# A four-layer conditioned network: gates that no longer wait for the absolute sums, one product for all sums, the splits of the extra units ahead of their activations, and the first sorted weights on ScalarE's queue

## What was changed

- `gate` waits for the biased input (`c2_sum`) in place of the absolute sums. Its product with the matrix of ones, 8 columns wide and made 16 times, goes; one product of 128 columns (`gate_sums`) behind the last gate takes its place, and `absum` keeps all 16 tiles.
- In the last step of layer 1 one gate moves forward, and both tiles of the dense group get their input product (`cond2`) one behind the other, ahead of the adapter's product; VectorE adds their biases one behind the other as well.
- At the start of layer 2 the last two inputs and the last four gates stand in one row behind the whole of the first dense input product. Its two halves change their banks, so that the first half of pass 1 waits for the activation of the second half of pass 0. `gate_top` stands one chunk earlier in pass 1.
- The weights of pass 3, the first sorted one, are loaded by ScalarE's queue; SyncE no longer waits for the table of experts ahead of the first gather.
- For the extra passes 15 and 16, `unit_hi` and `unit_lo` of the next unit stand ahead of the activations of the pass, where they stood behind them.

```diff
         def gate(pe, n):
...
-            pe.wait_ge(abs_done, n + 1)
+            pe.wait_ge(c2_sum, n + 1)
             for c in range(C):
-                pe.matmul(ps[6][:, LOGITS + 4 * n:LOGITS + 4 * n + E2], gate_cond(n)[:, c * P:(c + 1) * P], gate_raw[:, c, :],
-                          start=(c == 0), stop=(c == C - 1))
-            pe.matmul(ps[6][:, ABS + 2 * TB * n:ABS + 2 * TB * (n + 1)], ones[:, :],
-                      absum[:, n % GT, :, :].rearrange("p k b -> p (k b)"), start=True, stop=True).then_inc(gate_mm, 1)
+                mm = pe.matmul(ps[6][:, LOGITS + 4 * n:LOGITS + 4 * n + E2], gate_cond(n)[:, c * P:(c + 1) * P],
+                               gate_raw[:, c, :], start=(c == 0), stop=(c == C - 1))
+            mm.then_inc(gate_mm, 1)
+
+        def gate_sums(pe):
+
+            pe.wait_ge(abs_done, 2 * GROUPS)
+            pe.matmul(ps[6][:, ABS:ABS + 2 * TB * TILES], ones[:, :], absum[:, :, :, :].rearrange("p n k b -> p (n k b)"),
+                      start=True, stop=True).then_inc(sums_mm, 1)
...
         def pre_bank(p, k):
-            return ps[0 if (p, k) == (0, 1) else SIDE[k]]
+            return ps[SIDE[k] if p else (0, SIDE[0])[k]]
...
                 if fs[0] % 2 == 0:
-                    pe.wait_ge(act_f, 2 * p + k + 1)
-                if p == 0 and k == 0:
+                    pe.wait_ge(act_f, FIRST + 2 if (p, k) == (1, 0) else 2 * p + k + 1)
+                if p == 0 and k == 1:
                     pe.wait_ge(x_new, 4 * GROUPS - 1 + FIRST)
...
-        def load_w1(sp, p):
+        def load_w1(eng, p):
...
             for q in range(1, UNITS + 1):
-                if q == 1:
-                    sp.wait_ge(table_done, 1)
-                    sp.wait_ge(w1_out, 16 * (GROUPS - 2))
-                if q < UNITS:
+                if 1 < q < UNITS:
                     load_w1(sp, first_pass(q))
                 batches = batch_values(slot_of(q, 0))
                 gather_cond(sp, q, batches)
@@ step1 of TensorE, for the last group (not n1)
                     l1_main(pe, G, 1, EARLY)
                     if not n1:
-                        cond2(pe, n)
+                        gate(pe, n - 1)
                     l1_turn(pe, G, 0)
                     l1_main(pe, G, 1, MIDDLE)
                     if n >= 0:
-                        cond2(pe, n if n1 else n + 1)
+                        cond2(pe, n)
+                    if not n1:
+                        cond2(pe, n + 1)
                     l1_adapt(pe, G, 0)
...
                     l1_main(pe, G, 1, LATE)
                     if not n1:
-                        gate(pe, n - 1)
                         return
@@ route of TensorE
                     l1_adapt(pe, last, 1)
-                    cond2(pe, GT * SORTED)
-                    gate(pe, GT * DENSE)
-                    cond2(pe, GT * SORTED + 1)
                     expert_in(pe, 0, (3,))
-                    for n in range(GT * DENSE + 1, 2 * GROUPS):
+                    for tt in range(GT):
+                        cond2(pe, GT * SORTED + tt)
+                    for n in range(GT * DENSE, 2 * GROUPS):
                         gate(pe, n)
-                    expert_in(pe, 1)
+                    gate_sums(pe)
+                    expert_in(pe, 1, (0, 1, 2))
                     gate_top(pe)
+                    expert_in(pe, 1, (3,))
                     expert_out(pe, 0, None, (0,))
@@ route of ScalarE
+                    act.wait_ge(table_done, 1)
+                    act.wait_ge(w1_out, 16 * (GROUPS - 2))
+                    load_w1(act, E2)
                     expert_act(act, 2, [(2, None)])
-                    act.wait_ge(table_done, 1)
...
                     for p in range(E2, PASSES):
+                        q = unit_of(p)
+                        if SORTED <= q < UNITS:
+                            for tt in range(GT):
+                                unit_hi(act, q + 1, tt)
...
                         expert_act(act, p, slots_of(p))
-                        if p == first_pass(unit_of(p)) and unit_of(p) < UNITS:
+                        if p == first_pass(q) and q < SORTED:
                             for tt in range(GT):
-                                unit_hi(act, unit_of(p) + 1, tt)
+                                unit_hi(act, q + 1, tt)
@@ step1 of VectorE
                         if n1:
                             cond_sum(dve, n1, tt)
-                        elif tt == 0:
-                            gate_cond_sum(dve, m)
                         else:
                             gate_abs(dve, m - 1)
...
+                        elif not n1 and tt == 0:
+                            for k in range(GT):
+                                gate_cond_sum(dve, m + k)
                         elif not n1:
-                            gate_abs(dve, m - 1 if tt == 0 else m)
+                            gate_abs(dve, m)
                         add_out(dve, G, tt)
-                        if not n1 and tt == 0:
-                            gate_cond_sum(dve, m + 1)
@@ route of GpSimd
+                        q = unit_of(p)
+                        if SORTED <= q < UNITS:
+                            for tt in range(GT):
+                                unit_lo(pool, q + 1, tt)
                         for k in range(2):
                             pool.wait_ge(act_hi, 2 * p + k + 1)
...
-                        if p == E2 - 1 or q and p == first_pass(q) and q < UNITS:
+                        if p == E2 - 1 or q and p == first_pass(q) and q < SORTED:
```

More of the change, by code:

```diff
@@ L232, in build @@
         sc = sb("sparsemax_scalars", [P, GT, 4])
-        absum = sb("abs_sums", [P, GT, 2, TB])
+        absum = sb("abs_sums", [P, TILES, 2, TB])
         coef = sb("coef", [P, TILES, E2])
@@ L307, in build @@
             sem("cond_gate_sum"), sem("coef_done"), sem("order_done"), sem("table_done"), sem("order_new"))
-        coef_new = sem("coef_new")
+        coef_new, sums_mm = sem("coef_new"), sem("gate_sums_mm")
         ones_set, zeroed = sem("ones_set"), sem("zeroed")
@@ L516, in expert_in @@
                 if fs[0] % 2 == 0:
-                    pe.wait_ge(act_f, 2 * p + k + 1)
-                if p == 0 and k == 0:
+                    pe.wait_ge(act_f, FIRST + 2 if (p, k) == (1, 0) else 2 * p + k + 1)
+                if p == 0 and k == 1:
                     pe.wait_ge(x_new, 4 * GROUPS - 1 + FIRST)
-                    order_of = products(0, (0,)) + products(0, (1,)) + products(1, (0, 1))
+                if p == 0 and fs[0] == 0:
+                    order_of = products(0, (0,)) + products(0, (1,)) + [n for f in fs[1:] for n in products(f, (0, 1))]
                 else:
@@ L630, in expert_act @@
                     act.wait_ge(gate_mm, GT * SORTED)
+                    act.wait_ge(abs_done, GT * SORTED)
                 act.wait_ge(act_f, n + FIRST)
@@ L675, in gate_cond_sum @@
                 dve.wait_ge(gate_mm, n - 1)
+                dve.wait_ge(abs_done, n - 1)
                 dve.wait_ge(c2_copy, n - 1)
@@ L684, in gate_abs @@
             dve.wait_ge(c2_sum, n + 1)
-            if n >= GT:
-                dve.wait_ge(gate_mm, n - 1)
             v = gate_cond(n).rearrange(by_batch, b=TB, c=C)
             for k, (lo, hi) in enumerate(((0, VIS), (VIS, S))):
-                r = dve.tensor_reduce(absum[:, n % GT, k, :], v[:, :, :, lo:hi], AX.XY, ALU.add,
+                r = dve.tensor_reduce(absum[:, n, k, :], v[:, :, :, lo:hi], AX.XY, ALU.add,
                                       apply_absolute_value=True)
@@ L772, in gate_scores @@
             dve.wait_ge(gate_mm, 2 * GROUPS)
+            dve.wait_ge(sums_mm, 1)
             sums = ps[6][:, ABS:ABS + 2 * TB * TILES].rearrange("p (n k b) -> p n k b", n=TILES, k=2)
@@ L984, in store_w1 @@
                          w1[:, e, :, c, :].bitcast(F32)).then_inc(w1_out, 16)
-        def load_w1(sp, p):
[L988 to L991, removed]
+        def load_w1(eng, p):
+            e = eng.value_load(table[0:1, expert_at(p):expert_at(p) + 1], min_val=0, max_val=E2 - 1)
+            eng.wait_ge(pre_mm, 2 * (p - E2) + 2)
+            eng.dma_start(w1[:, p % E2].rearrange("p h c d -> p (h c d)").bitcast(F32),
+                          w1_d[bass.ds(e, 1)].rearrange("a p n -> (a p) n")).then_inc(w1_in[p % E2], 16)
         def gather_cond(sp, q, batches):
@@ L1043, in route_sync @@
                       .then_inc(coef_out, 16)
+                    sp.wait_ge(table_done, 1)
+                    sp.wait_ge(w1_out, 16 * (GROUPS - 2))
                     load_w1(sp, E2 + 1)
@@ L1795, in route @@
                                 .then_inc(act_lo, 1)
-                        q = unit_of(p)
-                        if p == E2 - 1 or q and p == first_pass(q) and q < UNITS:
+                        if p == E2 - 1 or q and p == first_pass(q) and q < SORTED:
                             for tt in range(GT):
```

## What the kernel has to compute

```python
# layer 1: base product + router (sparsemax) over 8 low-rank adapters
# layer 2: cond = per-batch 32x32 mix of x with a bias; then
def _L2_ffn_ref(h, gate_w, gate_b, w1, b1, w2, b2):
    text_strength = jnp.mean(jnp.abs(h[:, vision_len:, :]), axis=(1, 2), keepdims=True)
    vision_strength = jnp.mean(jnp.abs(h[:, :vision_len, :]), axis=(1, 2), keepdims=True)
    modality_ratio = text_strength / (vision_strength + 1e-08)
    router_input = jnp.concatenate([h, broadcast(modality_ratio)], axis=-1)
    gate_scores = jax.nn.softmax(router_input @ gate_w + gate_b, axis=-1)
    top_val, top_idx = jax.lax.top_k(gate_scores, 2)          # of 3 experts
    top_val = top_val / (jnp.sum(top_val, axis=-1, keepdims=True) + 1e-08)
    pre = jnp.einsum('bsd,edf->ebsf', h, w1) + b1[:, None, None, :]
    act = jnp.stack([jnp.tanh(pre[0]), gelu(pre[1]), silu(pre[2])])
    expert_out = jnp.einsum('ebsf,efd->ebsd', act, w2) + b2[:, None, None, :]
    for i in range(2):
        j = top_idx[:, 0, i]                                   # by a batch's token 0
        moe_out = moe_out + top_val[..., i:i + 1] * expert_out[j, batch_idx]
    return moe_out
# x: 64 batches x 32 rows x 512; 16 tiles of 128 rows (4 batches each), 8 groups of 2 tiles
```

## Where the time went without the edit

| | |
|---|---|
| time, median of 3 (lowest to highest) | 535.39 us (531.17 to 536.42) |
| profiled execution, its own time | 535.47 us |
| its span | 533.6 us |
| mean granted TensorE clock | 0.952 |
| TensorE busy | 499.1 us (94%) |
| VectorE / ScalarE / GpSimd busy | 262.5 / 209.1 / 219.2 us |
| share of TensorE in the chain that ended last | 84% |
| layer 1 / layer 2 / layer 3 | about 97 to 213 / 213 to 466 / 466 to 534 us |

### Profiler output for the unedited kernel

One profiled execution on the slowest core, in us unless ns is written; L12 is line 12 of the kernel. 1 busy time (PEld: TensorE's weight loads), 2 busy tenths in 40 slices (PEclk: granted clock), 3 DMA queues, 4 the chain that ended last, 5 costly groups with the idle time before them and its releaser, 6 DMA issues.

```text
span 533.6 us, 10004 instructions
## 1 busy us (share of the span) xinstructions
PE 499.1 (94%) x3122; PEld 451.6 (85%) x3122; DVE 262.5 (49%) x653; ACT 209.1 (39%) x380; POOL 219.2 (41%) x165
## 2 busy tenths in 40 slices
PE   8979999999999999999699999999996959999992
PEld 7658898899999998998688899988995859888882
DVE  2875655577667776565113243436454132734331
ACT  2521213243233322262338646565457537433300
POOL 3344656644444333231234342434523131676670
PEclk9887999999999999979799999999998879999997
DMA  7976573315666562155868888676450750022323
GB/s 285 244 257 218 160 249 115 108 49 170 217 217 204 199 216 65 41 181 194 205 227 300 264 259 323 219 248 235 154 200 1 273 187 20 14 57 72 81 67 105
DMA packets 55475, 92.06 MB, mean 173 GB/s; under 512 B 17432, under 2 KB 38552, under 8 KB 53352
## 3 DMA queue, kind: packets, MB, share of 16 engines
q1 hardware_dynamic: 54256, 88.02, 52.0%
q10 hardware_dynamic: 1168, 3.42, 1.9%
HBM read 72.74 MB, written 18.95 MB: 172 GB/s over the span
## 4 chain that ended last, share of the span: by engine, by line
PE 84%; issue 4%; DVE 3%; ACT 2%; DMA 2%; POOL 1%; SPq 1%; ACTq 1%; DVEq 0%
PE bank L526 20%; PE bank L544 16%; PE bank L408 16%; PE bank L420 11%; PE bank L377 5%; PE bank L370 5%; PE bank L474 3%; PE bank L464 3%; PE bank L435 2%; DMA windows<-in_windows 2%; ACT act_f L620 2%; PE bank L1231 1%; POOL cond_lo L905 1%; DVE mix_kernels_split L1168 1%; DMA cond_f<-c_scratch 1%
## 5 line engine op out<-in xcount | busy, mean ns | idle before, releaser
L526 PE MATMUL bank<-cond_hi,w_rows 128*128 128x256 f32 x608 | 117.8, 295 | 1.7 <-issue 1.7
L1793 POOL TENSOR_TENSOR act_lo<-act_f,act_hi 128x512 fp32r<-128x512 f32 x38 | 51.3, 1350 | 148.9 <-ACT act_hi L632 148.9
L526 PE MATMUL bank<-cond_lo,w_rows 128*128 128x256 f32 x304 | 90.1, 298 | 16.1 <-issue 11.6
L526 PEld LDWEIGHTS bank<-cond_hi,w_rows 128*128 128x128 f32 x608 | 100.7, 203 | 2.4 <-issue 1.7
L888 POOL TENSOR_TENSOR cond_lo<-cond_f,cond_hi 128x512 fp32r<-128x512 f32 x48 | 71.5, 1491 | 69.4 <-ACT cond_hi L552 65.8
L544 PE MATMUL bank<-w_rows,act_hi 128*128 (+1 forms) x304 | 95.8, 396 | 0.0
L900 POOL TENSOR_TENSOR x_rows<-x_rows,ffn_bias 128x512 f32<-128x512 f32 (+1 forms) x48 | 65.1, 1357 | 62.3 <-DVE act_f L756 55.2
L620 ACT ACTIVATE act_f<-bank,small 128x256 f32 (+1 forms) x148 | 60.6, 472 | 76.4 <-PE bank L526 75.3
L726 DVE SCALAR_TENSOR_TENSOR x_rows<-bank,coef_pass,x_rows 128x512 f32<-128x512 f32 (+1 forms) x32 | 24.0, 751 | 110.6 <-PE bank L544 108.0
L526 PEld LDWEIGHTS bank<-cond_lo,w_rows 128*128 128x128 f32 x304 | 61.3, 203 | 18.2 <-issue 17.2
L552 ACT ACTIVATE cond_hi<-cond_f 128x512 fp32r<-128x512 f32 x48 | 30.1, 627 | 92.1 <-DVE cond_f L660 48.8
(11 more groups left out here) (188 smaller groups left out, 674.5 us busy)
## 6 DMA issues: line engine op xcount, KB each, us to landing
w_rows<-w_scratch SPq DMA_DIRECT2D x16, 2048.0 KB, 7.9
windows<-in_windows SPq DMA_DIRECT2D x12, 512.0 KB, 6.0
stage<-in_w SPq DMA_DIRECT2D x12, 512.0 KB, 4.5
w_scratch<-w_rows SPq DMA_DIRECT2D x6, 1024.0 KB, 5.4
cond_f<-c_scratch SPq DMA_DIRECT2D x72, 64.0 KB, 3.4
x_rows<-in_x SPq DMA_DIRECT2D x8, 512.0 KB, 7.2
x_rows<-x_scratch SPq DMA_DIRECT2D x56, 64.4 KB, 2.0
x_scratch<-x_rows SPq DMA_DIRECT2D x7, 512.0 KB, 6.1
```

What stands on the lines that cost most here:

```text
L526: mm = pe.matmul(pre_bank(p, k)[:, (f % 2) * GR:(f % 2 + 1) * GR], (w1h, w1l)[a][:, p % E2, c, f * P:(f + 1) * P], (ch, cl)[w][q % 2][:, c ...
L1793: pool.tensor_tensor(al[p % 2][:, 2 * k:2 * k + 2, :], af[:, 2 * k:2 * k + 2, :], ah[p % 2][:, 2 * k:2 * k + 2, :].bitcast(F32), ALU.subtr ...
```

## Forecast, written ahead of the run

The prediction took TensorE, busy 94% of the span, to bound the kernel. It summed 535.4 - 14 (extra passes) - 5 (first sorted pass) - 3 (layer 1) = 513.4 us, predicting 513 us, range 506 to 523 us.

## Measured

The kernel now needs 4.4% less time.

| | before | after |
|---|---|---|
| median (lowest to highest), 4 runs each | 535.17 us (531.17 to 536.42) | 510.75 us (508.19 to 513.28) |
| ratio, 95% interval | | 0.956 (0.949 to 0.962) |
| profiled execution, time / span | 535.47 / 533.6 us | 512.20 / 510.4 us |
| mean granted TensorE clock | 0.952 | 0.972 |
| TensorE busy | 499.1 us (94%) | 492.2 us (96%) |

A forecast was written before the change was run, and what follows sets the result against it.

The forecast's parts named there:

- the order of the splits in the two extra passes: Extra passes of layer 2: with splits ahead of the activations, inputs are ready before TensorE asks; 14 of 15.9 us surplus saved.
- The fear that ScalarE had little slack: Extra passes: the gather must land before the splits and ScalarE has little slack, so 14 us was counted, not 15.9.
- The hole at the first sorted pass: First sorted product, layer 2: the hole of about 4 us nearly closes and half of 2.8 us of clock returns; 5 us.
- Layer 1: Layer 1: fifteen products with the matrix of ones go, 0.2 us each; 3 us less 0.3 for the wide one.
- the row of gates: Start of layer 2: neutral; sums come about 1 us earlier, but pass 1 awaits the second activation of pass 0.

## Looking back

### Why the prediction was right, and where it was not

**The main cause is the order of the splits in the two extra passes.** The forecast gave this part 14 of 22 us, and 24.4 us were measured. Before, ScalarE first did all activations of a pass (three functions on each of two halves, with table loads between them), and only then could it and GpSimd make the high and low halves of the next unit's gathered input (the split), so TensorE stood for nearly 6 us twice and ran its next products at a lower clock. With the splits ahead, the stretch from pass 15 to pass 18 fell from 49.7 to 34.3 us: 15.4 us, of which 11.3 us were idle time of TensorE and 4.1 us the lower clock (busy 38.1 against 34.0 us for the same products, at 0.86 and 1.00 of full speed). With this order alone undone in the changed kernel the stretch took 50.3 us and the kernel 524.4 us; with it alone put into the kernel before, 34.1 us and 519.4 us, beside 531.2 us for the kernel before in the same set of runs. The fear that ScalarE had little slack was borne out but cheap: it reached the activations of pass 15 late by its wait for the gather, and TensorE stood 0.3 us for it.

**The hole at the first sorted pass: forecast 5 us, got 1.1 us at most. This step failed.** The forecast let the hole of about 4 us nearly close and gave back half of the 2.8 us that the lower clock cost the product behind it. TensorE stood 4.4 us before and 4.4 us after, and the product took 8.08 us in place of 8.54 us. The whole stretch from the start of pass 1 to the end of that product fell from 39.2 to 38.1 us, which is no more than it varies by among kernels with the same transfers (37.0, 38.1 and 39.0 us). It was argued that the gather would no longer stand behind the 2 MB of weights, since they move to ScalarE's queue, and that gate_top one chunk earlier would bring the gather forward. The second half came true: counted from the start of pass 1, the gather was issued at 16.8 us in place of 20.8 us, and VectorE's wait for gate_top fell from 2.83 to 0.43 us. The first half did not. The weights themselves were asked for only 1.1 us earlier (16.5 us after the start of pass 1 in place of 17.6 us), as they wait for the order too. The gather's 0.5 MB and the weights' 2 MB ran side by side, and the gather took 5.7 to 8.1 us to land where it had taken 2.7 to 4.5 us. ScalarE could split the first tile after 26.6 us in place of 26.4 us. With the weights issued behind the gather, its transfers landed in 1.7 to 3.3 us, but then TensorE waited 4.8 us for the weights and began its product after 30.6 us, as before the change (30.8 us).

So neither order of the two helped. What fits all these runs is that the hole is set by 2.5 MB that can only be asked for once the order is known, whichever part goes first: from the first of these requests to the split of the second tile the core's transfers moved 2.6 MB before (9.7 us at 273 GB/s) and 2.7 MB after (11.4 us at 236 GB/s). That is argued and not shown, as no run took bytes out. With the weights put back on the old queue the stretch took 38.7 us, against 37.0, 38.1 and 39.0 us in three kernels that have them on ScalarE's, and the product began 31.4 us after pass 1 against 29.8 to 30.9 us; the move of the queue is worth about 1 us at most. The Trainium skill bears on this in "DMA: Bandwidth & Descriptors", section "Issuing engines are not separate DMA queues": transfers of all issuing engines run on the same 16 engines and interleave, and a second issuing engine saves only the time of issue. The traces here agree: a transfer of the gather landed in 7.2 us (median) beside the weights on the other queue, and in 1.8 us ahead of them.

**Layer 1: forecast 3 us with the row of gates, got 5.2 us in layer 1 and 0.2 us in the row.** The products with the matrix of ones were sized rightly at 0.2 us (a row of one shows 0.37 us, but it overlaps its neighbours, and 0.23 us of it stand in the chain of waits; 12 of the 16 stand in layer 1, 2.8 us). What was missed is a wait: every second gate stood for VectorE's absolute sums, which its logits do not read, five of them 0.25 us and the last 0.17 us, 1.4 us more. With the sums per tile put back into the changed kernel, layer 1 took 4.65 us more, and 1.05 us stood in the chain for such a gate where it is 0.79 us now. The 0.5 us between that and 5.2 us may be the new order of the last step of layer 1; this was not run by itself. That the row of the last gates at the start of layer 2 would be neutral was right: 13.7 us before, 13.4 us after.

**Not foreseen: 1.4 us in the steady sorted passes.** An input product of 48 matmuls took 5.76 us before and 5.63 us after, at a granted clock of 1.00 in both. It was 5.63 or 5.64 us in the four variants of the changed kernel, and 5.76 us in the kernel before with only the order of the splits. So it goes with the rest of the change, though none of its lines stands in these passes. Which of them does it is open. One candidate is the place of the weights in memory: the tile of the absolute sums grew by 448 bytes per partition (16 tiles of sums in place of 2), in the changed kernel and in all four of its variants, and the first-layer weights that the input product reads are allocated behind it, so their address can have moved. The output product, whose weights are allocated ahead of that tile, took 5.60 us before and 5.59 us after. No run moved the weights alone.

**The sum.** In the two profiled executions the stretches give 15.4 + 5.2 + 0.2 + 1.1 + 1.4 = 23.3 us by the parts of layers 1 and 2. Ahead of them layer 0 ran 2.6 us longer, and behind pass 18 the end came 2.4 us sooner, in code that is the same; over seven such profiles layer 0 alone ran from 92.0 to 97.8 us. The forecast of 513 us came within 2.3 us, but in part by luck, because two misses cancelled: 4 us too much at the first sorted pass, 5 us too little in the extra passes, layer 1 and the steady passes together.

### What to carry to other kernels

When an engine prepares the next stage's input behind the present stage's long work, ask only whether its own input has landed: putting the 1.1 us of split ahead of 9 us of activations cost the activations next to nothing and gave TensorE 15 us, idle time and clock together. A second queue is no second path: count the bytes that must arrive after the last decision, and divide by the rate at which all of them come. A wait on a result that an instruction doesn't read can cost even where it looks hidden; look for the odd duration (1.05 beside 0.79 us) in a group whose shapes are all the same.

### What the runs showed of the hardware

- A 64 KB transfer of the gather landed in 1.8 us (median of the eight) with no weights on their way, in 3.6 and 4.0 us behind 2 MB in its own queue that had been issued 3 us before (the kernel before, and the changed one with the weights put back), and in 7.2 us beside 2 MB in another queue issued at the same time.
- The same 48 matmuls, 256 columns wide, on operands of the same shapes took 5.76 us in one program and 5.63 us in another at the same granted clock: 120 against 117 ns each.
- After a hole of 3.8 to 5.9 us the next input product took 7.3 to 8.5 us (twelve holes in seven kernels), from its start to that of the next product 1.5 to 2.6 us more than the steady one. The granted clock was 0.50 of full speed, the 1.2 GHz level, when the product began: in the kernel before, behind a hole of 5.9 us, it was 0.50 over the first 3.8 us of the product and 0.87 over the 4.2 us behind them. So the clock cost 1.5 to 2.6 us on top of such a hole's idle time.

```profile
433.24:437.00 3.76, 3.76 (x17) 3.76 (x18) 0.00 (x0) 0.00 (x0) 0.00 (x0) 0.50 0.18 57
437.00:441.20 4.20, 4.20 (x32) 4.20 (x32) 0.00 (x0) 2.20 (x5) 0.20 (x1) 0.87 0.00 0
```

The columns are those of the windows above.
